# Filling the stacks of q and k from on-chip tiles, three terms in 48 rows, without a round trip through DRAM

### Which function is being tuned?

```python
h = _layernorm(x) * (1 + ca) + sa
q = (h @ Wq.T + bq).reshape(b, s, 16, 16) * jnp.cos(rot)
k = (h @ Wk.T + bk).reshape(b, s, 16, 16) * jnp.sin(rot)
v = (h @ Wv.T + bv).reshape(b, s, 16, 16)
scores = jnp.einsum('bshd,bthd->bhst', q, k) / np.sqrt(dh) * spiral_weight[None, :, None, None]
attn = jax.nn.softmax(scores, axis=-1)
out = jnp.einsum('bhst,bthd->bshd', attn, v).reshape(b, s, d) @ Wo.T + bo
x = x + ga * out                      # then layernorm, experts, x + gb * ffn
```

### Which lines change?

`qk_dram` is gone. Each half of a stack is filled by six transfers straight from the tiles `qk_hi` and `qk_lo`, which are now one tile for each of q and k and each half of the channels. The weights, biases and factors are reordered on the host so that partition `8 d + h` of a half holds channel d of head h, and one transfer takes 128 partitions to 16 rows of 8 heads. `q_st` holds hi, hi, lo and `k_st` holds hi, lo, hi in rows 0 to 47; the term lo times lo is gone. The zero rows are set by two memsets for each stack (rows 32 to 63, rows 64 to 127). ScalarE's evacuation of q and k waits until the stacks of the batch before, both halves, have been filled from the tiles. The products still run over 128 rows.

```diff
-PART_ROWS = (0, 32)
-STACK = 64
+STACK_AT = (((0, 16), (32,)), ((0, 32), (16,)))
+STACK_PARTS = 3
...
                 for half in range(KD):
                     if n1:
 
                         ge(sp, s["scores2"], (n1.n - 1) * H - H // KD * (KD - 1 - half))
                         heads = slice(half * 8, (half + 1) * 8)
...
+                        for j, part in enumerate((qk_hi, qk_lo)):
+                            for i, stack in enumerate((q_st, k_st)):
+                                if half == 0 and j == 0:
+                                    sp.wait_ge(s["qk"[i] + "_evac"], n1.done())
+                                if half == 0 and j == 1:
+                                    sp.wait_ge(s["qk_split"], n1.done(2, i + 1))
+                                ge(sp, s["rest_zero"], 4)
+                                for r in STACK_AT[i][j]:
+                                    sp.dma_start(stack[r:r + DH, n1.p, heads].bitcast(F32),
+                                                 part[i][half][:].bitcast(F32))\
+                                        .then_inc(stacked[n1.p][half], 16)
...
-                        g.tensor_tensor(qk_lo[:, i], qk[:, i], qk_hi[:, i].bitcast(F32), ALU.subtract)\
-                            .then_inc(s["qk_split"], 1)
+                        for k in range(KD):
+                            ins = g.tensor_tensor(qk_lo[i][k][:], qk[:, i, k], qk_hi[i][k][:].bitcast(F32), ALU.subtract)
+                        ins.then_inc(s["qk_split"], 1)
...
-                        ge(act, s["qk"[j] + "_stored"], n1.n * 64)
+                        for half in range(KD):
+                            ge(act, stacked[1 - n1.p][half], (n1.pair + n1.p) * STACK_LOADS)
...
             for st in (q_st, k_st):
-                v.memset(st[64:P].bitcast(F32), 0.0).then_inc(s["rest_zero"], 1)
+                for r in (32, 64):
+                    v.memset(st[r:2 * r].bitcast(F32), 0.0).then_inc(s["rest_zero"], 1)
...
+    def by_channel(columns):
+        return columns.reshape(-1, KD, H // KD, DH).swapaxes(2, 3).reshape(-1, D)
```

More of the change, by code:

```diff
@@ L109, in attention @@
 def attention(nc, x, cT, wmod, wqT, wkT, wvT, woT, bq, bk, bv, bo, spiral, helix, gate_w, h2_dram, x1_dram, modr_dram,
-              xs_dram, qk_dram, ident, padt, wk_all, base, run):
+              xs_dram, ident, padt, wk_all, base, run):
     ctx = ExitStack()
@@ L150, in attention @@
         qk = sb("qk", [P, 2, KD, S])
-        qk_hi = sb("qk_hi", [P, 2, KD, S], F32R)
-        qk_lo = sb("qk_lo", [P, 2, KD, S], F32R)
+        qk_hi = [[sb(f"qk_hi{i}{k}", [P, S], F32R) for k in range(KD)] for i in range(2)]
+        qk_lo = [[sb(f"qk_lo{i}{k}", [P, S], F32R) for k in range(KD)] for i in range(2)]
         q_st = sb("q_st", [P, 2, H, S], F32R)
@@ L207, in attention @@
             ln_stats ln_aggr half_v seed rstd z_ready zT_ready h1_ready h1_lo_ready
-            q_ready k_ready q_evac k_evac qk_split q_stored k_stored v_ready v_evac
+            q_ready k_ready q_evac k_evac qk_split v_ready v_evac
             scores1 max_done nm_hi nm_lo nm_turned nmx_ready scores2 probs pv_done o_evac
@@ L222, in attention @@
         block = ctx.enter_context(nc.Block())
-        STACK_LOADS = 16 * 2 * len(PART_ROWS)
+        STACK_LOADS = 16 * 2 * STACK_PARTS
         @block.sync
@@ L252, in step @@
                     sp.dma_start(xs[:, n0.p], tokens(x, n0)).then_inc(x_loaded[n0.p], 16)
[L253 to L262, removed]
                 for half in range(KD):
@@ L370, in step @@
                         pool.wait_ge(s[name], n1.done())
-                        ge(pool, s["qk"[i] + "_stored"], n1.n * 64)
-                        g.tensor_tensor(qk_lo[:, i], qk[:, i], qk_hi[:, i].bitcast(F32), ALU.subtract)\
-                            .then_inc(s["qk_split"], 1)
+                        for k in range(KD):
+                            ins = g.tensor_tensor(qk_lo[i][k][:], qk[:, i, k], qk_hi[i][k][:].bitcast(F32), ALU.subtract)
+                        ins.then_inc(s["qk_split"], 1)
                     if n6:
@@ L439, in affine @@
                 for k in range(KD):
-                    ins = a.activation(out[:, k], bank[:, k], ACT.Identity, bias=shifts[:, k:k + 1],
+                    ins = a.activation(out[k], bank[:, k], ACT.Identity, bias=shifts[:, k:k + 1],
                                        scale=scales[:, k:k + 1])
@@ L459, in step @@
                         ge(act, s["h1_lo_ready"], n0.n)
-                        affine(h1, ps_m[1], cm1[:, n0.p, LN_SCALE1:], cm1[:, n0.p, LN_SHIFT1:])
+                        affine([h1[:, k] for k in range(KD)], ps_m[1], cm1[:, n0.p, LN_SCALE1:], cm1[:, n0.p, LN_SHIFT1:])
                     if n0 and i == 14:
                         ge(act, s["v_ready"], n0.n)
-                        affine(h1_hi, ps_m[1], cm1[:, n0.p, LN_SCALE1:], cm1[:, n0.p, LN_SHIFT1:])\
+                        affine([h1_hi[:, k] for k in range(KD)], ps_m[1], cm1[:, n0.p, LN_SCALE1:], cm1[:, n0.p, LN_SHIFT1:])\
                             .then_inc(s["h1_ready"], 1)
@@ L469, in step @@
                         ge(act, s["attT_ready"], n4.n)
-                        affine(att, ps_m[2], cm4[:, n4.p, GATE1:], cm4[:, n4.p, 12:]).then_inc(s["att_evac"], 1)
+                        affine([att[:, k] for k in range(KD)], ps_m[2], cm4[:, n4.p, GATE1:], cm4[:, n4.p, 12:]).then_inc(s["att_evac"], 1)
                     if n3 and i == 5:
@@ L477, in step @@
                         ge(act, s["qk_split"], n1.n * 2 - 1 + j)
-                        ge(act, s["qk"[j] + "_stored"], n1.n * 64)
+                        for half in range(KD):
+                            ge(act, stacked[1 - n1.p][half], (n1.pair + n1.p) * STACK_LOADS)
                         ge(act, s["bias_done"], 1)
-                        for out in (qk, qk_hi):
-                            ins = affine(out[:, j], ps_m[j], trig[:, j], bias_s[:, j])
+                        for out in ([qk[:, j, k] for k in range(KD)], [part[:] for part in qk_hi[j]]):
+                            ins = affine(out, ps_m[j], trig[:, j], bias_s[:, j])
                         ins.then_inc(s["qk"[j] + "_evac"], 1)
@@ L865, in scores1 @@
                 if h % 8 == 0:
-                    ge(pe, s["rest_zero"], 2)
+                    ge(pe, s["rest_zero"], 4)
                     pe.wait_ge(stacked[n.p][h // 8], (n.pair + 1) * STACK_LOADS)
@@ L1489, in program @@
     yk_dram = nc.dram_tensor("yk_scratch", [TOK * TOPK, D], F32, kind="Internal").ap()
-    qk_dram = nc.dram_tensor("qk_scratch", [2, 2, 2, DH, H, S], F32, kind="Internal").ap()
     with ExitStack() as ctx:
@@ L1498, in program @@
         attention(nc, x, cT, wmod, wqT, wkT, wvT, woT, bq, bk, bv, bo, spiral, helix, gate_w, h2_dram, x1_dram,
-                  modr_dram, xs_dram, qk_dram, ident, padt, wk_all, base, run)
+                  modr_dram, xs_dram, ident, padt, wk_all, base, run)
         ffn(nc, wall, h2_dram, x1_dram, modr_dram, xs_dram, yk_dram, ident, padt, wk_all, base, run, out)
@@ L1510, in halves, with stacked @@
         return vector.reshape(KD, P).T
+    def by_channel(columns):
+        return columns.reshape(-1, KD, H // KD, DH).swapaxes(2, 3).reshape(-1, D)
+    def stacked(vector):
+        return halves(by_channel(vector))
     def columns(experts, shared):
@@ L1520 @@
     data = {
-        "x": a["attn_x"], "cT": a["c"].T, "wmod": a["wmod"], "wqT": a["attn_Wq"].T, "wkT": a["attn_Wk"].T,
-        "wvT": a["attn_Wv"].T, "woT": a["attn_Wo"].T, "bq": halves(a["attn_bq"]), "bk": halves(a["attn_bk"]),
-        "bv": a["attn_bv"], "bo": halves(a["attn_bo"]), "spiral": halves(np.repeat(a["attn_spiral_weight"], DH)),
-        "helix": halves(a["attn_helix_rotation"]),
+        "x": a["attn_x"], "cT": a["c"].T, "wmod": a["wmod"], "wqT": by_channel(a["attn_Wq"].T), "wkT": by_channel(a["attn_Wk"].T),
+        "wvT": a["attn_Wv"].T, "woT": a["attn_Wo"].T, "bq": stacked(a["attn_bq"]), "bk": stacked(a["attn_bk"]),
+        "bv": a["attn_bv"], "bo": halves(a["attn_bo"]), "spiral": stacked(np.repeat(a["attn_spiral_weight"], DH)),
+        "helix": stacked(a["attn_helix_rotation"]),
         "gate_w": a["ffn_gate_w"], "wall": wall,
```

### What does the profiler show before the change?

One profiled execution on the slowest core, in us unless ns is written; L12 is line 12 of the kernel. 1 busy time (PEld: TensorE's weight loads), 2 busy tenths in 40 slices (PEclk: granted clock), 3 DMA queues, 4 the chain that ended last, 5 costly groups with the idle time before them and its releaser, 6 DMA issues. The chain is left out here.

```text
span 1375.0 us, 26029 instructions
## 1 busy us (share of the span) xinstructions
PE 954.9 (69%) x7421; PEld 871.4 (63%) x7421; DVE 890.7 (65%) x2243; ACT 568.2 (41%) x1184; POOL 777.9 (57%) x1067
## 2 busy tenths in 40 slices
PE   3257887776778777786851018789999999856763
PEld 2256776666667666675741017788998999756663
DVE  7044576666667666676751207897887788649998
ACT  0234544444445444442410105666666666522220
POOL 5322235665676566667477105888888888822232
PEclk9768889999999889898965558999999999968775
DMA  3333444454555554545222685456665566358774
GB/s 105 78 101 107 114 121 151 143 155 144 163 164 149 154 158 147 155 152 172 89 98 102 240 296 181 141 157 179 184 183 171 179 177 179 93 196 281 257 264 150
DMA packets 134442, 220.97 MB, mean 161 GB/s; under 512 B 17859, under 2 KB 107181, under 8 KB 130224
## 3 DMA queue, kind: packets, MB, share of 16 engines
q1 hardware_dynamic: 108560, 164.23, 40.1%
q0 software_dynamic: 21408, 51.18, 10.3%
q10 hardware_dynamic: 4352, 4.20, 0.9%
HBM read 130.07 MB, written 97.57 MB: 166 GB/s over the span
## 5 line engine op out<-in xcount | busy, mean ns | idle before, releaser
L1400 PE MATMUL ps_gu<-x_hi,gu_s 128*96 128x256 f32 x1272 | 287.7, 311 | 56.8 <-DVE act L1381 48.2
L1167 POOL DMA_INDIRECT yk_scratch<-y_sb,ids x254 | 272.1, 1071 | 70.7 <-issue 55.0
L644 DVE TENSOR_REDUCE mx<-ps 128x2 f32<-128x512 f32 x256 | 175.5, 688 | 186.9 <-PE ps L871 183.8
L1400 PEld LDWEIGHTS ps_gu<-x_hi,gu_s 128*96 128x96 f32 x1272 | 205.2, 180 | 59.3 <-issue 43.7
L505 ACT ACTIVATE pt<-ps 128x512 f32<-128x512 f32 x256 | 152.4, 606 | 197.7 <-PE ps L885 193.8
L347 POOL DMA_INDIRECT xs_scratch<-rows,slot_u x192 | 191.5, 998 | 64.6 <-issue 61.4
L871 PE MATMUL ps<-k_st,q_st 128*128 128x256 f32 x512 | 123.9, 326 | 108.0 <-issue 69.3
L1400 PE MATMUL ps_gu<-x_lo,gu_s 128*96 128x256 f32 x636 | 191.5, 301 | 0.0
L871 PEld LDWEIGHTS ps<-k_st,q_st 128*128 128x128 f32 x512 | 85.3, 208 | 129.9 <-issue 110.5
L883 PE MATMUL ps<-q_st,k_st 128*128 128x256 f32 x512 | 144.9, 303 | 3.1 <-ACT pt L505 1.5
L885 PE MATMUL ps<-nmx,sel 128*128 128x256 f32 x512 | 139.5, 293 | 0.0
(11 more groups left out here) (199 smaller groups left out, 2274.5 us busy)
## 6 DMA issues: line engine op xcount, KB each, us to landing
xin<-xs_scratch SPq DMA_DIRECT2D x127, 264.0 KB
wres<-yk_scratch SPq DMA_DIRECT2D x16, 1536.0 KB, 6.8
q_st<-qk_scratch SPq DMA_DIRECT2D x64, 256.0 KB
k_st<-qk_scratch SPq DMA_DIRECT2D x64, 256.0 KB
xs_scratch<-padt SPq DMA_DIRECT2D x33, 264.0 KB, 2.6
qk_scratch<-qk_hi SPq DMA_DIRECT2D x64, 128.0 KB
qk_scratch<-qk_lo SPq DMA_DIRECT2D x64, 128.0 KB
wres<-in_wall SPq DMA_DIRECT2D x1, 5120.0 KB, 28.5
```

The lines of the kernel that those rows point to most:

```text
L644: v.tensor_reduce(mx[:, :, h], ps1[h % 2][:], axis=AX.X, op=ALU.max).then_inc(s["max_done"], 1)
L1167: g.indirect_dma_start(out=yk_dram, out_offset=bass.IndirectOffsetOnAxis(ap=ids[:, c % IB, i:i + 1], axis=0), in_=y_sb[:, c % YB, i], in_o ...
L1400: ins = t.matmul(out, a, b, start=start and i == 0, stop=stop and i == len(terms) - 1)
```

### How fast was the old version?

| | |
|---|---|
| median of 3 runs | 1374.41 us |
| profiled execution's own time / its span | 1376.96 / 1375.0 us |
| busy TensorE / VectorE / ScalarE / GpSimd, share of the span | 69% / 65% / 41% / 57% |
| mean granted TensorE clock | 0.855 |
| one steady step (411 to 451 us): busy TensorE / VectorE / ScalarE / GpSimd | 30.30 / 25.23 / 17.57 / 24.75 us of 40 |
| the same step: DMA share, GB/s | 0.54, 154 |

### Faster or slower?

The edit saved 6.0% of the run time.

The changed kernel takes 1292.32 us (median of 4 runs, 1287.66 to 1300.09) where the kernel before takes 1375.41 us beside it: a ratio of 0.9397, 95% interval 0.9336 to 0.9459, some 83 us less. The profiled execution is the slowest of the four (1300.09 us, span 1298.4 us), so its trace shows a little less than the whole gain.

A forecast was written before the change was run, and what follows sets the result against it. The prediction took the attention step to be closed by the loop from projection through DRAM to landed stacks. 1374 us less 64 for shorter steps plus 17 for memsets gave 1327; it predicted 1325 us, range 1285 to 1380.

The forecast's parts named there:

- The loop: Attention step: projection, split, DRAM store from 418.25 us, loads from 431.32 us, landing near 450.9 us; dropping the round trip opens it.
- The waits of 4.7 to 4.9 us at the heads of the steps: Head of each attention step: TensorE waits 4.70, 4.87 and 4.88 us for the stacks.
- The second half of each stack: Its six transfers, about 1 us each to issue, some 8 us to land, end near 450 us; step 35 to 36 us.
- The slow products: Behind the stack wait, 256-column products take 0.41 us, later 0.28 us; over some 20 products about 2 us.
- The gain of 4 us a step, 64 us over 16 batches: Attention steps fall from about 39.5 us to 35 to 36 us, saving about 64 us in all.
- The memsets, 17 us: VectorE's prologue before the first LayerNorm: four memsets for two, 6.88 us each with 1.7 us ahead, add about 17 us.
- The way to a slower kernel: Second-half transfers land some 16 us after issue, delaying ScalarE's evacuation: step 43 us, kernel about 1445 us; slower by over 1%: 0.13.
- The sum: Whole kernel: 1374 - 64 + 17 = 1327 us.

### Why the time fell inside the range, and the reason given did not hold

**The main cause.** The gain comes from four loads a step that the change removed, not from leaving DRAM. Each wrote one part of k to two groups of 16 rows through a broadcast of outer size 2. For 20 us a step exactly two 8 KB packets of the stack loads were in flight, which fits four loads that ran on two DMA engines, one packet each at a time, and kept them busy for that long. An estimate of the rest takes it to fall on these two as on the other fourteen, which the trace, without engine numbers, can't show: the DMA share of a step was 0.53, so 0.53 x 39.5 us x 16 is 335 us of engine time, less 40 for the loads, over 16 is 18.4 us. Together 38.4 us of a step of 39.5: by this estimate two full engines set the step, while the mean of all engines showed half. In line with it, SyncE's queue had fewer than two packets in flight for only 7.1 us of the 120 from 380 us; with the four loads made plain it was 29.8 us. The runs show the cause. With these loads alone split into plain loads of 16 rows, still through DRAM and with all four terms, the kernel took 1273.17 us against 1379.57. With four such broadcast transfers a step put behind the changed kernel's own it took 1411.73 us; with 1.5 MB a step more, spread over all engines, it took 1293.23 us.

**The loop.** The prediction said that projection, split, store to DRAM, load and landing close the step, and that dropping the round trip opens it. This is the step that failed. The waits of 4.7 to 4.9 us at the heads of the steps were read rightly, and they went. But the load that ended them was late because of the two engines, not because of its way: before, it landed some 17 us after issue (434.05 to 450.9 us); through DRAM all the same, without the broadcast loads, the stacks land 5.3 to 7.3 us after issue in the median, the waits at the heads are gone, and the step is 34.2 us. Signs stood in the trace before: `xs` and `h_scratch`, plain transfers of 256 KB, took 19 us to land while the mean DMA share was 0.53, and the issue of `modbc` at 440.36 us held SyncE for 7.22 us where it takes 0.35 us in the changed kernel. Here the queue was late at half load because much of its load lay on few engines.

**The second half of each stack.** The prediction expected its transfers to take about 1 us each to issue and some 8 us to land, to hold back ScalarE's next evacuation of q, and so to end a step of 35 to 36 us, where TensorE alone would allow 33. An issue took 0.6 us, the transfers landed in 3.6 to 5.9 us in the median, and ScalarE's evacuation of q waited for none of them from 280 to 600 us, only for TensorE's projection. The full step of 34.7 us came near the number in another way. The first score products of the batches from 253 to 499 us are alternately 33.3 us and 36.0 to 37.1 us apart: the short steps are the 33, and in each long one VectorE stands still for 3.6 to 4.3 us (below). That this stall makes them long is read from the trace; no run took it away.

**The slow products.** About 2 us a step were put on products that took 0.41 us behind the wait for the stacks, where they later took 0.28 us. They went only in part: behind TensorE's new wait for the negated maxima they take 0.41 us again, and the granted TensorE clock over the last eight steps of the attention rose from 0.90 to 0.93.

**The gain of 4 us a step, 64 us over 16 batches.** This term of the sum was mis-sized. Between VectorE's statistics of the second and of the sixteenth batch (a marker in every step) 91.0 us were gained, 45.3 over the last nine steps (5.0 each) and 45.7 over the first five (9.1 each). The steps in which the pipeline fills have less TensorE work, but all the loads of the stacks, so the two engines held them at 34 to 37 us, the first at 51.5 us, all the same; with only the k loads made plain they take 25 to 31 us, the first 39.0 us. The prediction took one full step for all. Behind the sixteenth batch's statistics another 11.6 us were gained (the last store of `h_scratch` is issued 124.6 us later, before 136.2 us).

**The memsets, 17 us.** Sized rightly: four at 6.88 us with 1.76 us ahead of each, and the second batch's statistics 17.4 us later, for 17 forecast. It is also the price by which the changed kernel falls behind: the kernel that keeps DRAM and two memsets, with plain k loads, has the same attention from the second batch's statistics to the last (460.9 us against 460.2) and ends about 19 us earlier. Beside that plain form, the on-chip way itself brought nothing that these runs can show.

**The way to a slower kernel.** Transfers landing 16 us after issue, with ScalarE's evacuation held back, would have given steps of 43 us and 1445 us. It didn't happen, but the mechanism is there: in the changed kernel with all transfers held until late in the step, ScalarE waited up to 14.0 us for the stacks, the step was 44.0 us and the kernel 1448.49 us.

**The sum.** It gave 1327 us, 35 more than the 1292 that came, a time near the lower end of the range. In the profiled execution the gain in the attention was larger by 39 us than the 64 in the sum (27 up to the sixteenth statistics, 11.6 behind them), the memsets cost what they were taken to cost, and the stretch behind the last store of `h_scratch` was 8.6 us longer than before, which no run explains; that execution is the slowest of the four. The change removed the broadcast loads along with the way through DRAM, so the time fell inside the range by luck: the right direction and a near step came from a cause that the prediction didn't have.

### What carries over to other kernels?

When transfers land late though the mean DMA share is low, ask how many engines each one runs on: look for a source or destination whose outermost size is small, such as a broadcast of 2, and for plain transfers behind it on the queue that land late too. Before building a new route, split that transfer into plain ones: here that one edit, in the old kernel, gained about 106 us where the new route gained 83. And when a change takes away several things at once, put the cheapest of them alone on the chip first.

### What did the runs show of the hardware?

- A broadcast of outer size 2 cost by its form and not by its bytes here: 1 MB a step in that form took the changed kernel from 1292 to 1412 us, 1.5 MB a step in plain transfers of 128 partitions left it at 1293 us.
- A memset of 8192 f32 elements in each partition took 6.88 us on 32 partitions and on 64 alike.
- Once the stacks are early, a stall of VectorE shows. In every second step VectorE stands still for some 4 us with no releaser in the profile (at 465.94 us for 4.0 us), and TensorE then waits 3.8 us for the negated maxima, which VectorE makes. The kernel before has such stalls too, 3.0 us at the longest from 280 to 680 us. VectorE's waits in the changed kernel from 412 to 482 us, a stretch of two steps; the second row is the stall:

```profile
DVE mx L634 <- PE ps L861: 9.5, 6, 3.8
DVE sc L683 <- issue: 4.0, 1, 4.0
```

  The kernel runs its steady steps in a loop of two steps, so this may be the turn of that loop; no run here tried it.
